# One core, two-layer graph block: the closing chain of the last two bodies by tile on VectorE, other places for three steps

## The chip, the cores and the metric

The kernel runs on one core of one Trainium2 chip. The metric is the device time of one execution in microseconds. TensorE (PE), VectorE (DVE), ScalarE (ACT), GpSimd (POOL) and SyncE (SP, which issues the DMAs) each run their own list of instructions in order, and wait for each other by semaphores.

## The reference

`x` is 128 graphs of 64 nodes with 384 features, `adj` 128 matrices of 64x64, all in float32. First comes an attention layer with 8 heads and a feed-forward part, and a norm of its sum with `x`. Then the graph part, which the change is about:

```python
def layer(h, params):                      # twice
    a = softmax(h @ h.T / sqrt(D))
    delta = a * adj
    attn = delta / (sum(delta, -1) + 1e-10)
    hl, hs, hr = h @ wl.T + b_l, h @ ws.T + b_s, h @ wr.T + b_r
    ctx = (attn * upper) @ hl + diag(attn)[:, None] * hs + (attn * lower) @ hr
    return relu((ctx - mean(ctx)) / sqrt(var(ctx) + 1e-12) * ln_w + ln_b)
out = layernorm(x + layer(layer(x)))       # per graph, over the 384 features
```

## The kernel before

8192 tokens are worked through in 32 steps of 256 tokens (two tiles of 128 tokens, four graphs). `attention_block` runs first and writes its output to the tensor `mid` in HBM; `graph_block` reads it and writes `out`.

`graph_block` is a software pipeline. `body(i, a, f, e, n)` (L1051 on SP, L1161 on TensorE, L1252 on ScalarE, L1370 on VectorE, L1440 on GpSimd) holds layer 0 of step a, layer 1 of step f = a - 1, the end (norm, affine, residual, last norm) of step e = a - 2, and the load of step n. Bodies 0 and 1 are written out, a hardware loop runs 2 to 30, and bodies 31, 32 and 33 are written out. In body 31 a is 31, f is 30, e is 29 and n is None. In body 32 a is None, f is 31, e is 30. In body 33 only e = 31 is left. Each engine does its part of a body in the order of its own `body`.

For one step and layer: TensorE transposes the input into PSUM (L1093), ScalarE copies it out plain (`hT`, for the scores) and rounded (`hT_hi`) (`copy_input`, L1206 in layer 1), GpSimd forms the rest `hT_lo` (`left_input`, L1410). TensorE computes the scores (L1108), VectorE their peaks and shift (L1292, L1294), ScalarE the exponentials (`exps`, L1214), VectorE the attention (`attention`, L1300 to L1320: product with the adjacency, row sum, reciprocal, scaling, upper and lower parts, diagonal and its sum). TensorE forms six products (`products`, L1131): tile t by matrix m, n = 3t + m, with m in the order LATER, EARLIER, ITSELF, nine matmuls each (three terms by three pieces of 128 features). Three banks are used in turn, so product n waits for the bias sum of product n - 3. VectorE adds the bias (`add_biases`, L1333) into `side` or, for ITSELF, into `itself`. TensorE transposes the attention's sides (L1141), ScalarE copies them (L1221), and TensorE forms the contexts (L1155) from sides and `side`. The products come token by token, the contexts graph by graph, so ITSELF is moved across partitions by DMA into `acc` (`move_itself`, L1043, two DMAs for each tile). Then VectorE adds contexts and `acc` times the diagonal (`sum_context`, L1341) and takes statistics (`context_moments`, L1348, L1352). GpSimd turns the variance into a scale and an offset by four small operations (`norm_terms`, L1418 to L1425), one of them a power of -0.5. ScalarE normalises (`norm_context`, L1231).

The end of a step: GpSimd scales and shifts by the rows `ln_w` and `ln_b` (`affine`, L1432 and L1435), VectorE adds the residual (`last_sum`, L1358, with `m_res` loaded at L1057) and takes statistics (L1362, L1367), GpSimd forms scale and offset (`norm_terms`), ScalarE normalises (`last_norm`, L1239), and SP stores both tiles in one DMA (L1071).

SP issues in order, per body: load of the next input, load of the residual of step e, `move_itself` and the adjacency loads, then the store of step e, which waits for ScalarE.

## Time and profile before

| what | value |
|---|---|
| three timed runs | 2334.32, 2329.6, 2334.21 us; median 2334.21 |
| the profiled execution | 2332.24 us |
| its span, first to last instruction | 2330.5 us |
| mean granted TensorE clock | 0.982 |
| busy share: TensorE, VectorE, ScalarE, GpSimd | 96%, 68%, 49%, 28% |
| graph part | first products at 1465 us, then to the end |

The span is the time between the first and the last instruction of the profiled execution; what lies around it is the difference to its time. Busy shares are averages over the whole span. Timelines give start and length in us from the start of the span; consecutive operations of one kind are merged with their count (x2), and overlap where the next starts before the last has ended. The idle time in brackets is that of the engine before the operation, with what ended it.

### The profile page before, as it was taken

The numbers are of one execution on the slowest core, as the hardware profiler recorded it, in microseconds if no ns is written. First come the engines' busy times: TensorE is split into PE (matmuls) and PEld (weight loads), VectorE is DVE, ScalarE is ACT, GpSimd is POOL, SyncE is SP. The second block draws the span as 40 slices with busy tenths as digits, with TensorE's granted clock in tenths as the row PEclk, the third lists the DMA queues.
The fourth block names the chain that finished last, engine by engine and source line by source line (L and its number), as shares of the span: only waits on it lengthen the run. The fifth ranks groups of instructions, "written<-read, shape, count | busy, mean of one in ns | idle before, by whom it ended". The sixth has DMA issues, their size and how long they took to land. (4 is left out here: it accounts for less than half of the span.)

```text
span 2330.5 us, 62415 instructions
## 1 busy us (share of the span) xinstructions
PE 2232.7 (96%) x21760; PEld 2112.6 (91%) x21760; DVE 1582.1 (68%) x3586; ACT 1139.0 (49%) x2748; POOL 655.1 (28%) x868
## 2 busy tenths in 40 slices
PE   4999999999999999999999995799999999999995
PEld 4999999999999999999999995798889888988884
DVE  5666766766766767767756764477777777777774
ACT  4555555555555555555555654243334333433342
POOL 0121221212212212112212211144444444444443
PEclk8999999999999999999999997899999999999998
DMA  5111111111111110110111102222223222322232
GB/s 183 30 43 35 35 43 35 35 43 35 35 47 31 38 47 28 42 43 28 42 43 31 39 29 89 67 80 81 77 75 93 79 77 75 95 77 77 75 86 56
DMA packets 118086, 133.88 MB, mean 57 GB/s; under 512 B 36128, under 2 KB 114336, under 8 KB 117792
## 3 DMA queue, kind: packets, MB, share of 16 engines
q1 hardware_dynamic: 118048, 133.39, 19.7%
q8 instruction: 22, 0.36, 0.1%
q14 instruction: 16, 0.13, 0.0%
HBM read 70.43 MB, written 25.17 MB: 41 GB/s over the span
## 5 line engine op out<-in xcount | busy, mean ns | idle before, releaser
L1131 PE MATMUL g_banks<-g_w_hi,g_hT_hi 128*128 128x384 f32 x1152 | 404.5, 351 | 13.0 <-issue 11.6
L1131 PE MATMUL g_banks<-g_w_lo,g_hT_hi 128*128 128x384 f32 x1152 | 390.2, 339 | 0.0
L1131 PE MATMUL g_banks<-g_w_hi,g_hT_lo 128*128 128x384 f32 x1152 | 389.9, 338 | 0.0
L750 DVE SCALAR_TENSOR_TENSOR gate<-tanh,half 128x256 f32<-128x256 f32 x384 | 197.1, 513 | 282.3 <-ACT tanh L578 281.4
L337 PE MATMUL hidden<-x1T_hi,w_hi 128*128 128x256 f32 x1056 | 305.6, 289 | 2.0 <-DVE x1T_lo L742 2.0
L576 ACT ACTIVATE half<-hidden,col 128x256 f32<-128x256 f32 x352 | 167.4, 475 | 282.1 <-PE hidden L337 281.3
L337 PE MATMUL hidden<-x1T_hi,w_lo 128*128 128x256 f32 x1056 | 296.9, 281 | 0.0
L337 PE MATMUL hidden<-x1T_lo,w_hi 128*128 128x256 f32 x1056 | 295.2, 280 | 0.0
L473 PE MATMUL y<-w_hi,h_hi 128*128 128x384 f32 x768 | 261.3, 340 | 0.0
L473 PE MATMUL y<-w_hi,h_lo 128*128 128x384 f32 x768 | 259.3, 338 | 0.0
L473 PE MATMUL y<-w_lo,h_hi 128*128 128x384 f32 x768 | 258.4, 336 | 0.0
L1131 PEld LDWEIGHTS g_banks<-g_w_hi,g_hT_hi 128*128 128x128 f32 x1152 | 217.7, 189 | 16.3 <-issue 12.6
L1131 PEld LDWEIGHTS g_banks<-g_w_lo,g_hT_hi 128*128 128x128 f32 x1152 | 218.0, 189 | 0.0
L1131 PEld LDWEIGHTS g_banks<-g_w_hi,g_hT_lo 128*128 128x128 f32 x1152 | 217.3, 189 | 0.0
L1333 DVE TENSOR_TENSOR g_side<-g_banks,g_row 128x384 f32<-128x384 f32 x256 | 142.4, 557 | 101.6 <-PE g_banks L1131 100.8
L337 PEld LDWEIGHTS hidden<-x1T_hi,w_hi 128*128 128x128 f32 x1056 | 199.2, 189 | 6.5 <-issue 2.4
L337 PEld LDWEIGHTS hidden<-x1T_lo,w_hi 128*128 128x128 f32 x1056 | 199.5, 189 | 0.0
L337 PEld LDWEIGHTS hidden<-x1T_hi,w_lo 128*128 128x128 f32 x1056 | 199.2, 189 | 0.0
L850 POOL TENSOR_SCALAR power<-power 128x2 f32<-128x2 f32 x64 | 17.0, 265 | 592.8 <-ACT squares L564 592.8
L337 PE MATMUL work<-xT_hi,w_hi 128*128 128x256 f32 x576 | 163.0, 283 | 14.2 <-DVE xT_lo L670 14.2
L756 DVE TENSOR_TENSOR h_lo<-gate,h_hi 128x256 fp32r<-128x256 f32 x384 | 169.2, 441 | 0.2
L578 ACT ACTIVATE tanh<-hidden,col 128x256 f32<-128x256 f32 x352 | 165.6, 471 | 0.0
(150 smaller groups left out, 5375.7 us busy)
## 6 DMA issues: line engine op xcount, KB each, us to landing
g_acc<-g_itself SPq DMA_DIRECT2D x256, 96.0 KB, 2.1
xT_in<-in_xT SPq DMA_DIRECT2D x32, 384.0 KB, 3.1
scratch<-scratch SPq DMA_DIRECT2D x128, 96.0 KB, 2.1
x_in<-in_x SPq DMA_DIRECT2D x32, 384.0 KB, 3.1
mid<-normed SPq DMA_DIRECT2D x32, 384.0 KB, 2.7
g_m_in<-mid SPq DMA_DIRECT2D x32, 384.0 KB, 3.3
g_m_res<-mid SPq DMA_DIRECT2D x32, 384.0 KB, 3.7
out<-g_result SPq DMA_DIRECT2D x32, 384.0 KB, 2.5
```

What stands on the lines that cost most here:

```text
L337: mm = pe.matmul(out, left[u](k), right[w](k), start=(n == 0), stop=(n == len(terms) - 1))
L473: mm = pe.matmul(y[:, t, 0:D], hh[:, c % DEPTH, t * P:(t + 1) * P], ww[:, W2 + c, :], start=(c == 0 and n == 0), stop=(c == FC - 1 and n = ...
L576: act.activation(half[:, c % 2, :], up[c], ACT.Identity, bias=col[:, C_B1 + c:C_B1 + c + 1], scale=0.5)
L578: act.activation(tanh[:, c % 2, :], up[c], ACT.Tanh, bias=col[:, C_B1 + c:C_B1 + c + 1], scale=0.5).then_inc(h_tanh.sem, 1)
L750: dve.scalar_tensor_tensor(out=gate[:, c % 2, :], in0=tanh[:, c % 2, :], scalar=1.0, in1=half[:, c % 2, :], op0=ALU.add, op1=ALU.mult).the ...
L756: dve.tensor_tensor(h_lo[:, c % DEPTH, :], gate[:, c % 2, :], h_hi[:, c % DEPTH, :].bitcast(F32), ALU.subtract)\
L850: pool.tensor_scalar(power[:, :], power[:, :], 1.0 / D, RMS_EPS, ALU.mult, ALU.add).then_inc(ready.sem, 1)
L1131: mm = pe.matmul(banks[:, 3 + n % 3, 0:D], x[:, k, t * P:(t + 1) * P], w[:, r + k, :], start=(q == 0), stop=(q == len(terms) - 1))
L1333: dve.tensor_tensor(dst, banks[:, 3 + n % 3, 0:D], row[:, R_BIAS + l * MATS + m, :], ALU.add)\
```

## The change

It acts on bodies 32 and 33 of the graph part, and moves one step out of body 31.

- ScalarE: `last_norm(29)` moves from the end of body 31 to body 32, behind `exps(1, 31)`. Body 33's `norm_context` and `last_norm` are gone; `close_norm` normalises tile 0 there.
- VectorE, body 32: `left_closing` takes over `hT_lo` of step 31 from GpSimd, ahead of the peaks. The old `last_sum(30)` is cut in two: `sum_last` goes ahead of bias sum 3, `last_moments` behind it.
- Step 31, layer 1 takes its products in the order LATER, ITSELF, EARLIER (`mats`), so ITSELF of the second tile is product 4. TensorE's contexts wait for LATER's bias sum, and for EARLIER's only ahead of the second half.
- VectorE, body 33: `close_context` and `close_sum` for each tile, then `close_norm` for tile 1. GpSimd only raises four variances to the power -0.5 (`power`) and forms tile 0's last offset.
- SP: the residual of step 31 is loaded behind step 31's `move_itself` in body 32 instead of body 33; the last step is stored by tile, in two DMAs.
- GpSimd, body 32: `affine(30)` waits for VectorE's `hT_left`.
- `u_shared` and `u_share` become one signal with two counts a step, in all bodies; operations and their order stay.

The diff; a line of "..." stands for lines left out.

```diff
@@ -905,6 +905,16 @@
...
+def mats(l, j):
+    return (LATER, ITSELF, EARLIER) if l == LAYERS - 1 and isinstance(j, int) and j == STEPS - 1 else (LATER, EARLIER, ITSELF)
+def closing(a, f):
+    return a is None and f is None
 def graph_block(nc, mid, adj, cols, rows, ident, masks, out, stage, piece_in):
@@ -990,8 +1000,7 @@
...
         u_sum = both(sig, "u_sum")
-        u_share = both(sig, "u_share")
-        u_shared = both(sig, "u_shared")
+        u_share = both(sig, "u_share", 2)
         u_diag = both(sig, "u_diag")
...
@@ -1013,6 +1022,7 @@
...
         g_normed = sig("g_normed")
+        variance, closed = sem("variance"), sem("closed")
...
@@ -1037,7 +1047,7 @@
...
             def move_itself(l, j, g):
-                sp.wait_ge(prod_biased[l].sem, prod_biased[l].upto(j, g * MATS + ITSELF))
+                sp.wait_ge(prod_biased[l].sem, prod_biased[l].upto(j, g * MATS + mats(l, j).index(ITSELF)))
                 sp.wait_ge(c_normed[l].sem, c_normed[l].upto(j - 1))
...
@@ -1048,13 +1058,16 @@
...
+            def load_res(e):
+                sp.wait_ge(g_summed.sem, g_summed.upto(e - 1))
+                sp.wait_ge(consts, 1)
+                sp.dma_start(m_res[:, :, :], in_steps[e]).then_inc(res_loaded.sem, 16)
             def body(i, a, f, e, n):
...
                     load_m(n)
-                if e is not None:
-                    sp.wait_ge(g_summed.sem, g_summed.upto(e - 1))
-                    sp.wait_ge(consts, 1)
-                    sp.dma_start(m_res[:, :, :], in_steps[e]).then_inc(res_loaded.sem, 16)
+                if e is not None and not closing(a, f):
+                    load_res(e)
                 if a is not None:
...
@@ -1065,13 +1078,20 @@
...
                     move_itself(1, f, 1)
-                if e is not None:
+                if a is None and f is not None:
+                    load_res(f)
+                if closing(a, f):
+                    sp.wait_ge(g_normed.sem, g_normed.upto(e))
+                    sp.dma_start(out_steps[e][:, 0, :], result[:, 0, :]).then_inc(stored.sem, 16)
+                    sp.wait_ge(closed, 1)
+                    sp.dma_start(out_steps[e][:, 1, :], result[:, 1, :]).then_inc(stored.sem, 16)
+                elif e is not None:
                     sp.wait_ge(g_normed.sem, g_normed.upto(e))
...
             pipeline(sp, body)
-            sp.wait_ge(stored.sem, stored.upto(STEPS - 1))
+            sp.wait_ge(stored.sem, stored.upto(STEPS - 1) + 16)
...
@@ -1116,7 +1136,7 @@
...
                 for n in range(first, end):
-                    t, m = n // MATS, n % MATS
+                    t, m = n // MATS, mats(l, j)[n % MATS]
                     if n >= 3:
...
@@ -1144,10 +1164,15 @@
...
                 pe.wait_ge(sT_copied[l].sem, sT_copied[l].upto(j))
-                pe.wait_ge(prod_biased[l].sem, prod_biased[l].upto(j, MATS + EARLIER))
                 pe.wait_ge(c_summed[1 - l].sem, c_summed[1 - l].upto(j - 2 if l == 0 else latest(j)))
-                pe.sem_inc(passed_pe, 1)
-                for m in range(2):
+                late = mats(l, j)[-1] == EARLIER
+                for m in (LATER, EARLIER):
+                    if m == LATER:
+                        pe.wait_ge(prod_biased[l].sem, prod_biased[l].upto(j, MATS + (0 if late else 1)))
+                        pe.sem_inc(passed_pe, 1)
+                    elif late:
+                        pe.wait_ge(prod_biased[l].sem, prod_biased[l].upto(j, MATS + 2))
+                        pe.sem_inc(passed_pe, 1)
                     for t in range(TILES):
...
@@ -1240,6 +1265,12 @@
...
+            def close_norm(e):
+                act.wait_ge(g_offset.sem, g_offset.upto(e, 2))
+                act.wait_ge(stored.sem, stored.upto(e - 1))
+                act.activation(result[:, 0, :], last[:, 0, :], ACT.Identity,
+                               bias=f_offset[:, 0:1], scale=f_rstd[:, 0:1]).then_inc(g_normed.sem, 1)
             def round_pieces(first, end):
...
@@ -1254,26 +1285,30 @@
...
                     copy_input(1, f)
-                if e is not None:
+                if e is not None and not closing(a, f):
                     norm_context(1, e)
...
                     exps(1, f)
+                if a is None and f is not None:
+                    last_norm(e - 1)
                 if n is not None:
...
                     norm_context(0, a)
-                if e is not None:
+                if closing(a, f):
+                    close_norm(e)
+                elif e is not None and (a is None or n is not None):
                     last_norm(e)
...
         def _(dve):
-            for pair in (u_peak, u_shift, u_near, u_kept, u_sum, u_share, u_shared, u_sided, u_diag, u_own,
+            for pair in (u_peak, u_shift, u_near, u_kept, u_sum, u_share, u_sided, u_diag, u_own,
                          prod_biased, c_summed, c_stats, c_moments):
...
@@ -1305,10 +1340,10 @@
...
                 dve.reciprocal(share[l][:, :], total[l][:, :]).then_inc(u_share[l].sem, 1)
+                dve.wait_ge(u_share[l].sem, u_share[l].upto(j, 0))
+                dve.tensor_tensor(att[l][:, :, :], att[l][:, :, :],
+                                  share[l][:, :, None].broadcast_to([P, TILES, NODES]), ALU.mult).then_inc(u_share[l].sem, 1)
                 dve.wait_ge(u_share[l].sem, u_share[l].upto(j))
-                dve.tensor_tensor(att[l][:, :, :], att[l][:, :, :],
-                                  share[l][:, :, None].broadcast_to([P, TILES, NODES]), ALU.mult).then_inc(u_shared[l].sem, 1)
-                dve.wait_ge(u_shared[l].sem, u_shared[l].upto(j))
                 dve.wait_ge(sT_ready[l].sem, sT_ready[l].upto(j - 1))
...
@@ -1321,7 +1356,7 @@
...
                 for n in range(first, end):
-                    t, m = n // MATS, n % MATS
+                    t, m = n // MATS, mats(l, j)[n % MATS]
                     dve.wait_ge(prod_ready[l].sem, prod_ready[l].upto(j, n))
...
@@ -1351,12 +1386,67 @@
...
-            def last_sum(e):
+            def left_closing(j):
+                dve.wait_ge(hT_rounded[1].sem, hT_rounded[1].upto(j))
+                dve.wait_ge(prod_ready[1].sem, prod_ready[1].upto(j - 1))
+                dve.tensor_tensor(hT_lo[1][:, :, :], hT[1][:, :, :], hT_hi[1][:, :, :].bitcast(F32), ALU.subtract)\
+                    .then_inc(hT_left[1].sem, 1)
+            def close_context(e, t):
+                dve.wait_ge(c_ready[1].sem, c_ready[1].upto(e))
+                dve.wait_ge(i_moved[1].sem, i_moved[1].upto(e))
+                dve.wait_ge(u_own[1].sem, u_own[1].upto(e))
+                dve.scalar_tensor_tensor(out=acc[1][:, t, :], in0=acc[1][:, t, :], scalar=own[1][:, t:t + 1],
+                                         in1=banks[:, 6 + t, 0:D], op0=ALU.mult, op1=ALU.add).then_inc(c_summed[1].sem, 1)
+                dve.wait_ge(c_summed[1].sem, c_summed[1].upto(e, t))
+                dve.bn_stats(stats[1][:, t, :], acc[1][:, t, :]).then_inc(c_stats[1].sem, 1)
+                dve.wait_ge(c_stats[1].sem, c_stats[1].upto(e, t))
+                dve.wait_ge(c_normed[1].sem, c_normed[1].upto(e - 1))
+                dve.sem_inc(passed_dve, 1)
+                dve.bn_aggr(moments[1][:, t, :], stats[1][:, t, :]).then_inc(c_moments[1].sem, 1)
+                dve.wait_ge(c_moments[1].sem, c_moments[1].upto(e, t))
+                dve.tensor_scalar(rstd[1][:, t:t + 1], moments[1][:, t, 1:2], 1.0, CTX_EPS, ALU.mult, ALU.add)\
+                    .then_inc(variance, 1)
+            def close_sum(e, t):
+                dve.wait_ge(g_summed.sem, g_summed.upto(e - 1))
+                dve.scalar_tensor_tensor(out=normed[1][:, t, :], in0=acc[1][:, t, :], scalar=moments[1][:, t, 0:1],
+                                         in1=row[:, R_LNW, :], op0=ALU.subtract, op1=ALU.mult).then_inc(g_scaled.sem, 1)
+                dve.wait_ge(c_offset[1].sem, c_offset[1].upto(e, t))
+                dve.wait_ge(g_scaled.sem, g_scaled.upto(e) + t)
+                dve.scalar_tensor_tensor(out=normed[1][:, t, :], in0=normed[1][:, t, :], scalar=rstd[1][:, t:t + 1],
+                                         in1=row[:, R_LNB, :], op0=ALU.mult, op1=ALU.add).then_inc(g_shifted.sem, 1)
+                dve.wait_ge(g_shifted.sem, g_shifted.upto(e) + t)
+                dve.wait_ge(res_loaded.sem, res_loaded.upto(e))
+                dve.wait_ge(g_normed.sem, g_normed.upto(e - 1))
+                dve.scalar_tensor_tensor(out=last[:, t, :], in0=normed[1][:, t, :], scalar=0.0, in1=m_res[:, t, :],
+                                         op0=ALU.max, op1=ALU.add).then_inc(g_summed.sem, 1)
+                dve.wait_ge(g_summed.sem, g_summed.upto(e) + t)
+                dve.bn_stats(f_stats[:, t, :], last[:, t, :]).then_inc(g_stats.sem, 1)
+                dve.wait_ge(g_stats.sem, g_stats.upto(e) + t)
+                dve.sem_inc(passed_dve, 1)
+                dve.bn_aggr(f_moments[:, t, :], f_stats[:, t, :]).then_inc(g_moments.sem, 1)
+                dve.wait_ge(g_moments.sem, g_moments.upto(e) + t)
+                dve.tensor_scalar(f_rstd[:, t:t + 1], f_moments[:, t, 1:2], 1.0, NORM_EPS, ALU.mult, ALU.add)\
+                    .then_inc(variance, 1)
+            def close_norm(e):
+                dve.wait_ge(g_offset.sem, g_offset.upto(e))
+                dve.wait_ge(stored.sem, stored.upto(e - 1))
+                dve.tensor_scalar(result[:, 1, :], last[:, 1, :], f_moments[:, 1, 0:1], f_rstd[:, 1:2],
+                                  ALU.subtract, ALU.mult).then_inc(closed, 1)
+            def sum_last(e):
                 dve.wait_ge(g_shifted.sem, g_shifted.upto(e))
...
                                          op0=ALU.max, op1=ALU.add).then_inc(g_summed.sem, 1)
+            def last_moments(e):
                 dve.wait_ge(g_summed.sem, g_summed.upto(e))
...
@@ -1368,17 +1458,25 @@
...
             def body(i, a, f, e, n):
-                if e is not None:
+                if closing(a, f):
+                    for t in range(TILES):
+                        close_context(e, t)
+                    for t in range(TILES):
+                        close_sum(e, t)
+                    close_norm(e)
+                elif e is not None:
                     sum_context(1, e)
...
                     add_biases(0, a, 0, 1)
-                if e is not None:
+                if e is not None and not closing(a, f):
                     context_moments(1, e)
...
                     add_biases(0, a, 2, 6)
+                if a is None and f is not None:
+                    left_closing(f)
                 if f is not None:
...
@@ -1387,10 +1485,16 @@
...
                     context_moments(0, a)
-                if f is not None:
+                if a is None and f is not None:
+                    sum_last(e)
+                    add_biases(1, f, 3, 4)
+                    last_moments(e)
+                    add_biases(1, f, 4, 6)
+                elif f is not None:
                     add_biases(1, f, 3, 6)
-                if e is not None:
-                    last_sum(e)
+                if a is not None and e is not None:
+                    sum_last(e)
+                    last_moments(e)
...
@@ -1427,6 +1531,19 @@
...
+            def power(e, k, values, done):
+                pool.wait_ge(variance, k + 1)
+                t = k % TILES
+                pool.tensor_tensor(values[:, t:t + 1], values[:, t:t + 1], half_power[:, t:t + 1], ALU.pow)\
+                    .then_inc(done.sem, 1)
+            def close_offset(e):
+                pool.wait_ge(g_offset.sem, g_offset.upto(e, 0))
+                pool.tensor_tensor(f_offset[:, 0:1], f_moments[:, 0, 0:1], f_rstd[:, 0:1], ALU.mult).then_inc(g_offset.sem, 1)
+                pool.wait_ge(g_offset.sem, g_offset.upto(e, 1))
+                pool.sem_inc(passed_pool, 1)
+                pool.tensor_scalar(f_offset[:, 0:1], f_offset[:, 0:1], -1.0, None, ALU.mult).then_inc(g_offset.sem, 1)
             def affine(e):
...
@@ -1438,17 +1555,25 @@
...
             def body(i, a, f, e, n):
-                if e is not None:
+                if e is not None and not closing(a, f):
                     norm_layer(1, e)
-                if f is not None:
+                if f is not None and a is not None:
                     left_input(1, f)
-                if e is not None:
+                if e is not None and not closing(a, f):
+                    if a is None:
+                        pool.wait_ge(hT_left[1].sem, hT_left[1].upto(f))
                     affine(e)
...
                     norm_layer(0, a)
+                if closing(a, f):
+                    power(e, 0, rstd[1], c_offset[1])
+                    power(e, 1, rstd[1], c_offset[1])
+                    power(e, 2, f_rstd, g_offset)
+                    close_offset(e)
+                    power(e, 3, f_rstd, g_offset)
                 if n is not None:
                     left_input(0, n)
-                if e is not None:
+                if e is not None and not closing(a, f):
                     norm_terms(e, g_moments, f_moments, NORM_EPS, f_rstd, f_offset, g_normed, g_offset)
...
```

## Rows read from the trace of the kernel before

**Rows 1.** TensorE's waits from 1500 us: engine line, waited for: total, times, longest.

```profile
PE g_banks L1108 <- ACT g_hT L1206: 5.3, 1, 5.3
...
PE g_banks L1131 <- DVE g_itself L1333: 1.4, 1, 1.4
```

**Rows 2.** Timeline, ScalarE, body 32: start, us, engine, line, operation, tiles, shapes [idle before].

```profile
2291.33 1.30 ACT L1239 ACTIVATE g_result<-g_last,g_f_offset,g_f_rstd 128x384 f32<-128x384 f32 x2 [4.17 <-POOL g_f_offset L1425]
2292.54 1.45 ACT L1206 ACTIVATE g_hT<-g_banks,g_col 128x256 f32<-128x256 f32 x3
2293.89 1.47 ACT L1206 ACTIVATE g_hT_hi<-g_banks,g_col 128x256 fp32r<-128x256 f32 x3
...
2297.30 0.31 ACT L1214 ACTIVATE g_att<-g_banks,g_shift 128x64 f32<-128x64 f32 x1 [0.76 <-DVE g_shift L1294]
```

**Rows 3.** Timeline, TensorE, bodies 31 and 32.

```profile
2287.89 0.88 PE L1093 MATMUL g_banks<-g_idn,g_normed 128*128 128x128 f32 x6
...
2308.75 1.52 PE L1155 MATMUL g_banks<-g_side,g_sT 64*64 64x384 f32 x16
```

**Rows 4.** Timeline, GpSimd, body 32.

```profile
2292.80 0.71 POOL L1420 TENSOR_TENSOR g_rstd<-g_rstd,g_half_power 128x2 f32<-128x2 f32 x1
...
2294.29 0.22 POOL L1425 TENSOR_SCALAR g_offset<-g_offset 128x2 f32<-128x2 f32 x1 [0.51 <-POOL g_offset L1422]
2295.44 1.80 POOL L1410 TENSOR_TENSOR g_hT_lo<-g_hT,g_hT_hi 128x768 fp32r<-128x768 f32 x1 [0.93 <-ACT g_hT_hi L1206]
```

**Rows 5.** Windows, all engines: stretch, length, busy (count) by engine, granted clock, DMA.

```profile
2294.00:2301.00 7.00, 5.21 (x36) 5.05 (x37) 1.99 (x3) 3.24 (x9) 5.62 (x4) 0.51 0.32 94
```

**Rows 6.** Chain that ended last, in order of time: start us, us, what.

```profile
2275.14 4.78 PE g_banks L1131 x27
...
2297.34 9.70 PE g_banks L1131 x45
```

**Rows 7.** Timeline, VectorE, bodies 32 and 33.

```profile
2291.90 0.41 DVE L1352 BATCH_NORM_AGGREGATE g_moments<-g_stats 128x2 f32<-128x6 f32 x2
...
2302.83 0.28 DVE L1300 TENSOR_TENSOR g_att<-g_att,g_near 128x128 f32<-128x128 f32 x1
...
2305.51 0.55 DVE L1333 TENSOR_TENSOR g_side<-g_banks,g_row 128x384 f32<-128x384 f32 x1
...
2308.86 0.56 DVE L1333 TENSOR_TENSOR g_itself<-g_banks,g_row 128x384 f32<-128x384 f32 x1 [1.22 <-PE g_banks L1131]
2309.33 0.95 DVE L1358 SCALAR_TENSOR_TENSOR g_last<-g_normed,g_m_res 128x768 f32<-128x768 f32 x1
2310.31 1.02 DVE L1362 BATCH_NORM_STATS2 g_f_stats<-g_last 128x6 f32<-128x384 f32 x2
2311.48 0.25 DVE L1367 BATCH_NORM_AGGREGATE g_f_moments<-g_f_stats 128x2 f32<-128x6 f32 x2
2312.55 1.14 DVE L1341 SCALAR_TENSOR_TENSOR g_acc<-g_acc,g_own,g_banks 128x384 f32<-128x384 f32 x2 [0.82 <-issue]
```

**Rows 8.** Timeline, ScalarE, last operation.

```profile
2326.29 1.30 ACT L1239 ACTIVATE g_result<-g_last,g_f_offset,g_f_rstd 128x384 f32<-128x384 f32 x2 [8.12 <-POOL g_f_offset L1425]
```

**Rows 9.** Groups by line and shape, VectorE: line, tiles, count, busy us, mean ns.

```profile
L734 DVE SCALAR_TENSOR_TENSOR res<-res,scale,row 128x384 f32<-128x384 f32 x64 | 39.0, 610 | 0.0
...
L742 DVE TENSOR_TENSOR x1T_lo<-hidden,x1T_hi 128x768 fp32r<-128x768 f32 x32 | 30.7, 958 | 28.5 <-ACT x1T_hi L570 28.5
```

**Rows 10.** Single lines, VectorE from 1500 us: ns min/median/max.

```profile
L1294 DVE TENSOR_SCALAR g_shift<-g_peak x61: 169/171/1478, 1515.2 to 2296.0; 128x2 f32<-128x2 f32 x61
...
L1316 DVE TENSOR_TENSOR g_diag<-g_att,g_mask x62: 280/284/1927, 1503.9 to 2304.5; 128x128 f32<-128x128 f32 x62
```

**Rows 11.** The page's part 6, DMA issues: count, KB, us to landing.

```profile
g_acc<-g_itself SPq DMA_DIRECT2D x256, 96.0 KB, 2.1
...
g_m_res<-mid SPq DMA_DIRECT2D x32, 384.0 KB, 3.7
out<-g_result SPq DMA_DIRECT2D x32, 384.0 KB, 2.5
```

## The prediction, made before the changed kernel was run

> **What bounds the kernel now.** I read the waits of TensorE from 1500 us on first. The graph part runs on TensorE without gaps, apart from the fill and its last two bodies: 5.3 us before the scores of the last step (layer 1, step 31), which wait for ScalarE's copy [rows 1], and then a shorter one before its products, which start at 2297.34 [rows 6]. Nothing that the diff does reaches the loop's arithmetic, so only these two bodies count. The chain in order of time then names the path: product 5's bias sum, the DMA of `itself`, and one serial chain of small operations to the last store. Last, the engines' timelines say who comes late, and why.
>
> In body 32 (a None, f = 31, e = 30) TensorE's input transposes end at 2288.77, but ScalarE starts the copy of them only at 2292.54, because `last_norm(29)` stands ahead of it and waits for GpSimd [rows 2, 3]. The rounded copy ends at 2295.36 [rows 2]; GpSimd's left part (1.80 us) ends at 2297.24 [rows 4], and the products start at 2297.34. The granted clock is 0.51 in that stretch [rows 5], the lower of TensorE's two levels, 1.2 GHz. In the chain 45 products take 9.70 us here, and 27 of an earlier body 4.78, 0.177 each [rows 6]; so the slow clock costs 9.70 - 45 x 0.177 = 1.7 us.
>
> From product 5's bias sum at 2308.86, `itself` needs until 2312.55 to be in `acc` [rows 7]. VectorE was free from 2311.73, so the DMA was last. From 2312.55 to the end of the last ScalarE operation at 2327.59 are 15.04 us, from there to the end of the span 2.9 us [rows 7, 8].
>
> **Part 1, the start of step 31.** `last_norm(29)` is moved behind `exps(1, 31)`. The copy can then start at about 2288.87, 3.67 earlier, and ends 2290.32 (first) and 2291.69 (rounded). Scores start at 2290.37. `left_closing` is now VectorE's: the nearest row for 128x768 is 0.958 us [rows 9]. VectorE is busy until 2292.31 with step 30's moments [rows 7], so the left part runs from 2292.34 to 2293.3, and the products start at 2293.4, 3.9 us earlier. For the clock the bounds are 0 and the 1.7 us of now: gaps of 1.6 and 2.1 us take the place of one of 5.3 and a shorter one, and no row lies between. I carry both; below they differ by 0.4 us only.
>
> **Part 2, what is late next.** If the products were the bound, their end would be about 2293.4 + 54 x 0.177 + 0.2 for the transposes of the sides = 2303.2, 5.6 us before now. But VectorE now has more ahead of the last bias sums, and two things reach into it.
> (a) GpSimd's scaling and shift of `normed` (`affine(30)`), as large as its left part of 1.80 us [rows 4]. Their input follows offset at 2294.51 [rows 4] plus ScalarE's 1.31, so they run about 2295.93 to 2299.7, beside the attention of step 31. VectorE can start attention at bias 1's end, 2297.2 to 2298.9 by the clock. In this trace an operation with two SBUF inputs that met a long GpSimd operation grew from 0.28 to 1.93 us, and the small scaling operation from 0.17 to 1.48 [rows 10]. I take the stall: the first product of attention waits for the first of the two (to 2297.75), the small sum behind it for the second (to 2299.85), and bias sum 2 is through near 2302.0. Attention with bias sum 2 takes 2.68 us to the start of the next operation [rows 7]; without a stall it would be through by 2299.9.
> The Trainium skill ("SBUF — State Buffer", Who interferes with whom) says that a VectorE instruction with two SBUF inputs and a GpSimd one that reads SBUF exclude each other for the whole instruction, by order of issue. By that rule the powers on GpSimd could hold up the closing's sums too, 0.71 us each [rows 4]; the sum doesn't count that.
> (b) `load_res(30)` stands behind the store of step 29 on SP's queue, and that waits for `last_norm(29)`, which now comes behind the normalisation of step 30 and the exponentials: 2294.55 + 1.31 + 0.5 + 1.30 = 2297.65 (0.5 an estimate for two exponentials of 0.31 and their short read-outs, which overlap; 1.30 the normalisation itself) [rows 2]. The residual's DMA is issued at 2298.2 and lands after 3.7 us [rows 11], at 2301.9. `sum_last(30)` has moved ahead of bias sum 3 and waits for it; bias sums 3 to 5 stand behind it on VectorE.
> Both come to about 2302. From there VectorE is the bound: the sum takes 0.87 to the next start, bias 3 0.47, the moments 1.17 and 0.19, bias 4 0.56 [rows 7]. The second `itself` product is now n = 4; its sum ends at 2305.2. Its DMA then takes what it took before, 2312.55 - 2309.42 = 3.13 us. Closing starts at 2308.3 instead of 2312.55: **4.25 us** earlier. With slow products attention starts when GpSimd ends, 2299.65, and with its 2.68 us the sum of step 30 starts at 2302.3, 0.4 us later. The other input, the contexts, is hidden: bias 5 ends at 2305.8, and half of the 1.52 us of contexts [rows 3] is left behind it, 2306.8.
>
> **Part 3, the closing.** Removed: two ScalarE normalisations, GpSimd's scaling and shift (2 x 1.8) and seven of its eight small operations from the path. Added on VectorE, by tile. Context: 0.61 (sum) + 0.55 (statistics) + 0.15 (gap before aggregation) + 0.20 + 0.17, and four handoffs of 0.03: 1.80 us. Sum: two of 0.61 [rows 9], one of 0.55, then 0.55 + 0.15 + 0.20 + 0.17 and six handoffs: 3.02 us. Twice each is 9.64 us. Then GpSimd's last power, 0.71 [rows 4] with 0.09 around it, and VectorE's last scaling of 128x384. No row has that one; between the 0.17 of a tiny one [rows 10] and 0.61 [rows 9] I take 0.5. Powers 0 to 2 and the offset lie beside VectorE's other tile. Sum 10.9 against 15.04: **4.1 us** saved. The last store carries half the bytes: between 2.1 us (96 KB) and 2.5 (384 KB) [rows 11], less some overlap with the first half's store, so 0 to 0.5, and I take **0.3**. `load_res(31)`, behind the `itself` DMAs on SP, lands by 2310.2, before the third sum wants it at 2313: nothing.
> The merged signal of the attention keeps operations and order; only wait values change. I take 0, bounds -0.05 and +0.05 us per body.
>
> Sum: 4.25 + 4.1 + 0.3 = 8.7 us, a span of 2321.8. The profiled execution took 2332.24 with a span of 2330.5, so 1.74 lie around it: **2323.5 us**. The runs of before were 2329.6 to 2334.32 with median 2334.21; the profiled one lies 2 below that median and near the middle of the runs. About 0.2% (4.7 us) is what can be told from no change.
>
> **Rivals.**
> A. TensorE's products stay the bound: no stall by (a), and the residual comes in time. VectorE then sums `itself` at about 2302.3, the DMA lands at 2305.4, and the gain is 3 us larger: 2320.4. For it: the median of the 62 diagonal products stayed at 0.284 us [rows 10], so such stalls are rare in the loop; against it: here both times are worked out to overlap, and the residual's landing alone gives nearly the same 2302. 0.12.
> B. Only the closing pays: VectorE's queue comes later than worked out (a slow residual of 4 us instead of 3.7, both GpSimd operations blocking in full, powers blocking in the closing for 2 x 0.71), and the start moves by 1 instead of 4. Gain 4 to 5 us: 2327.7. 0.22.
> C. Slower. The merged signal `u_share` makes VectorE's waits in the loop depend on 2 x step instead of step, worked out in registers in all 62 attentions. `u_sided` follows them, and TensorE's transposes of the sides wait for that. It takes the gain away from 8.7/62 = 0.14 us per attention on the path, and at 0.3 it gives 2323.5 + 62 x 0.3 = 2342.1. Against it: TensorE lost only 1.4 us to VectorE's sums in the whole graph part [rows 1], so there is cover. 0.03.
> D. The new order doesn't do what it says (the copy of step 31 still late for another signal): the closing's 4.4 alone, 2327.8. In the profile it would look like B, except that ScalarE's copy stays at 2292. 0.05.
>
> **How the numbers follow.** The forecast has 0.58, between 2320.5 and 2326. The range takes in A and B with the spread of single runs, 2317.5 to 2329.5. Faster by over 0.2%: the forecast, A and a good half of B and D, 0.81; within 0.2%: 0.15; slower: C and an unlucky layout, 0.04.
>
> **What would show it.** Part 1: ScalarE's copy for step 31 at 2289, the left part on VectorE 0.96 us long, products near 2293.4; the clock of 2290 to 2300 says which bound holds. Part 2: the sum of step 30 on VectorE released by the DMA of `g_m_res` or by attention that ended late; an attention operation of over 1 us shows (a); VectorE without idle from there to bias sum 5; the last context sum released by the DMA of `g_acc`. Part 3: 10.9 us from the first context sum to the end of the last scaling, and sums of 0.61 that aren't lengthened. Wrong: a closing of over 13 us, a start later than 2311, or another spacing of the bodies before 2288.

## The result and the profile after

Six runs of the changed kernel have a median of 2322.41 us (2321.24 to 2323.62), six of the kernel before 2333.97 (2329.6 to 2334.32). The ratio is 0.9957, 95% interval 0.9946 to 0.9967. The profiled execution took 2323.25 us with a span of 2321.5, against 2332.24 and 2330.5.

Single executions of the versions below differ by up to 7.3 us in what comes before body 32, with nearly the same work there. So everything below is counted from one mark: the start of TensorE's last input transposes of step 31 [rows 3]. It lies at 2287.89 before and at 2287.61 after, so 0.28 of the 9.0 us between the spans lies before the mark.

| us from the mark | before | after | difference |
|---|---|---|---|
| first product of step 31 | 9.45 | 5.39 | -4.06 |
| first context sum of body 33 | 24.66 | 21.02 | -3.64 |
| end of the last normalisation | 39.70 | 31.56 | -8.14 |
| end of the span | 42.61 | 33.89 | -8.72 |

The medians lie 11.6 us apart, the marks say 8.7. A later batch, with 16 runs of the kernel before (2331.59) and five of the changed one (2323.01), has 8.6, so the marks are the better measure.

The last two bodies start like this. Timeline of ScalarE after, which answers to rows 2:

```profile
2288.52 1.48 ACT L1231 ACTIVATE g_hT<-g_banks,g_col 128x256 f32<-128x256 f32 x3 [1.64 <-PE g_banks L1113]
2289.88 1.48 ACT L1231 ACTIVATE g_hT_hi<-g_banks,g_col 128x256 fp32r<-128x256 f32 x3
2294.78 1.31 ACT L1256 ACTIVATE g_normed<-g_acc,g_offset,g_rstd 128x384 f32<-128x384 f32 x2 [3.42 <-POOL g_offset L1529]
...
2296.57 1.30 ACT L1264 ACTIVATE g_result<-g_last,g_f_offset,g_f_rstd 128x384 f32<-128x384 f32 x2
```

Timeline of TensorE after (rows 3), and the waits of TensorE from 1500 us (rows 1: total, times, longest):

```profile
2290.05 0.92 PE L1128 MATMUL g_banks<-g_hT 128*64 128x64 f32 x24 [1.57 <-ACT g_hT L1231]
2293.00 0.41 PE L1151 MATMUL g_banks<-g_w_hi,g_hT_hi 128*128 128x384 f32 x1 [2.04 <-issue]
...
2293.84 0.52 PE L1151 MATMUL g_banks<-g_w_lo,g_hT_hi 128*128 128x384 f32 x1
...
2296.72 0.52 PE L1151 MATMUL g_banks<-g_w_lo,g_hT_hi 128*128 128x384 f32 x1
```

```profile
PE g_banks L1151 <- issue: 2.0, 1, 2.0
...
PE g_banks L1128 <- ACT g_hT L1231: 1.6, 1, 1.6
```

The copy starts 0.04 us after the transposes end, where it was 3.8. The wait of 5.3 us became 1.6, the second one is 2.0. The clock still falls, not at once but after the products' fourth matmul: ten matmuls take 0.52 us each (the rows at 2293.84 and 2296.72 are the first and the last of them) instead of 0.34. The granted clock is 1.00 from 2290 to 2293, 0.50 from 2293.84 to 2297.04 and 0.99 in the 3 us behind it. The window of rows 5, which shows 0.51 before, now shows 0.78:

```profile
2294.00:2301.00 7.00, 7.00 (x34) 7.00 (x33) 3.44 (x7) 3.09 (x8) 3.92 (x4) 0.78 0.32 90
```

VectorE from step 31's rest to the first context sum (rows 7), then GpSimd (rows 4):

```profile
2291.94 0.96 DVE L1392 TENSOR_TENSOR g_hT_lo<-g_hT,g_hT_hi 128x768 fp32r<-128x768 f32 x1
...
2297.98 0.56 DVE L1368 TENSOR_TENSOR g_itself<-g_banks,g_row 128x384 f32<-128x384 f32 x1 [1.74 <-PE g_banks L1151]
2298.45 1.69 DVE L1335 TENSOR_TENSOR g_att<-g_att,g_near 128x128 f32<-128x128 f32 x1
...
2302.09 0.55 DVE L1368 TENSOR_TENSOR g_side<-g_banks,g_row 128x384 f32<-128x384 f32 x1
2302.55 0.95 DVE L1446 SCALAR_TENSOR_TENSOR g_last<-g_normed,g_m_res 128x768 f32<-128x768 f32 x1
...
2305.20 0.53 DVE L1368 TENSOR_TENSOR g_itself<-g_banks,g_row 128x384 f32<-128x384 f32 x1
...
2308.63 0.61 DVE L1400 SCALAR_TENSOR_TENSOR g_acc<-g_acc,g_own,g_banks 128x384 f32<-128x384 f32 x1 [2.44 <-DMA g_acc<-g_itself]
```

```profile
2292.23 0.72 POOL L1522 TENSOR_SCALAR g_rstd<-g_moments 128x2 f32<-128x2 f32 x1 [1.22 <-DVE g_moments L1387]
...
2294.53 0.22 POOL L1529 TENSOR_SCALAR g_offset<-g_offset 128x2 f32<-128x2 f32 x1 [0.51 <-POOL g_offset L1526]
2296.24 1.84 POOL L1549 TENSOR_TENSOR g_normed<-g_normed,g_row 128x768 f32<-128x768 f32 x1 [1.49 <-ACT g_normed L1256]
2298.16 1.84 POOL L1552 TENSOR_TENSOR g_normed<-g_normed,g_row 128x768 f32<-128x768 f32 x1
...
2312.18 0.86 POOL L1537 TENSOR_TENSOR g_rstd<-g_rstd,g_half_power 128x1 f32<-128x1 f32 x1 [1.15 <-DVE g_rstd L1409]
...
2318.09 0.57 POOL L1537 TENSOR_TENSOR g_f_rstd<-g_f_rstd,g_half_power 128x1 f32<-128x1 f32 x1 [1.11 <-DVE g_f_rstd L1432]
```

Three things are to be seen. Attention's first product takes 1.69 us where it took 0.28, and it ends just behind GpSimd's shift (2298.16 + 1.84 = 2300.00). From there to bias sum 4 (2305.20) VectorE waits for no other engine, although TensorE had finished product 4 at 2302.7. And GpSimd's first small operation takes 0.72 instead of 0.19: it met VectorE's `hT_lo` (2291.94 to 2292.90).

The chain of work that ended last, as the profile infers it (start, us, what), runs from that small operation over ScalarE and the store of step 29 to the residual's DMA, which lands at 2302.25, 0.30 us ahead of the sum of step 30:

```profile
2292.23 0.73 POOL g_rstd L1522
...
2298.39 3.86 DMA g_m_res<-mid
```

The closing on VectorE, which took the place of rows 7's last line to rows 8, and the last store on SP's queue:

```profile
2309.28 0.56 DVE L1403 BATCH_NORM_STATS2 g_stats<-g_acc 128x6 f32<-128x384 f32 x1
...
2312.02 0.61 DVE L1415 SCALAR_TENSOR_TENSOR g_normed<-g_acc,g_moments,g_row 128x384 f32<-128x384 f32 x1
2312.73 0.62 DVE L1419 SCALAR_TENSOR_TENSOR g_normed<-g_normed,g_rstd,g_row 128x384 f32<-128x384 f32 x1
...
2317.85 0.15 DVE L1432 TENSOR_SCALAR g_f_rstd<-g_f_moments 128x1 f32<-128x1 f32 x1
2318.69 0.48 DVE L1439 TENSOR_SCALAR g_result<-g_last,g_f_moments,g_f_rstd 128x384 f32<-128x384 f32 x1 [0.69 <-POOL g_f_rstd L1537]
```

```profile
2317.74 0.35 SPq L1085 DMA_DIRECT2D out<-g_result  x1
2319.20 0.34 SPq L1087 DMA_DIRECT2D out<-g_result  x1
```

### The profile page after: what moved, and what is told of

Same layout as the page of the kernel before. It is cut to its first block and busy times, and to the rows that moved or that the text cites. A ratio compares the mean times of both kernels' runs of the same rounds, so it can differ in the third digit from the quotient of the medians.

```text
span 2321.5 us, 62478 instructions
## 1 busy us (share of the span) xinstructions
PE 2232.7 (96%) x21760; PEld 2112.1 (91%) x21760; DVE 1589.9 (68%) x3597; ACT 1138.8 (49%) x2745; POOL 651.6 (28%) x863
```

## Experiments

The marks of all profiled runs, in us from the start of the same transposes. "Slow" counts the matmuls of over 0.5 us among the 54 of step 31's products; "bias sum 1" and "sum of step 30" are the starts of these operations on VectorE; "closing" is the start of the first context sum of body 33.

| run | slow | first product | bias sum 1 | sum of step 30 | closing | span's end |
|---|---|---|---|---|---|---|
| before | 10 | 9.45 | 14.46 | 21.44 | 24.66 | 42.61 |
| after | 10 | 5.39 | 10.37 | 14.94 | 21.02 | 33.89 |
| a0_after | 18 | 5.40 | 11.53 | 14.94 | 21.03 | 33.90 |
| e1_old_closing | 10 | 5.41 | 10.40 | 14.98 | 21.06 | 39.02 |
| e2_norm_first | 14 | 8.57 | 14.17 | 17.34 | 23.38 | 36.18 |
| e3_residual_early | 17 | 5.41 | 11.51 | 14.95 | 20.99 | 33.81 |
| e4_sum_behind | 10 | 5.41 | 10.37 | 17.49 | 20.19 | 33.07 |
| e5_biases_first | 18 | 5.40 | 11.53 | 16.73 | 20.21 | 33.10 |
| e6_affine_short | 10 | 5.40 | 10.37 | 14.75 | 20.86 | 33.68 |
| e7_both_away | 15 | 5.42 | 11.16 | 14.32 | 20.28 | 33.15 |
| e9_left_on_pool | 18 | 8.52 | 14.66 | 17.82 | 24.15 | 36.98 |
| e10_order_back | 17 | 5.40 | 11.50 | 14.93 | 21.36 | 34.17 |
| e11_filler | 0 | 5.40 | 8.80 | 15.05 | 21.03 | 33.89 |
| e12_filler_order | 0 | 5.41 | 8.86 | 15.26 | 18.57 | 31.42 |

The theory: step 31 ends where VectorE's list ends, and that list is held at 14.9 by GpSimd and nearly as late by the residual. The main rival: TensorE's products, with their clock, set the end.

**a0_after**, the changed kernel unchanged.

> The changed kernel once more, beside the others. Both theories expect what it showed: 2322.4 us, closing sums starting 21.0 us after the last transposes of step 31 (2308.63 - 2287.61), and 10.5 us from there to the end of the last scaling.

2323.01 us (2321.43 to 2324.26, 5 runs), ratio 0.9959 (0.9946 to 0.9973). Here 18 matmuls were slow instead of ten, bias sum 1 came 1.16 us later, and the sum of step 30 started at 14.94 all the same: the first evidence against the rival. Attention's first product took 0.52, because it started later and waited for the same end of GpSimd's shift.

**e1_old_closing**, bodies 31 and 32 as changed, body 33 as before. The main line of the edit is below; body 33's waits, the residual's place and the single store go back with it.

```diff
 def closing(a, f):
-    return a is None and f is None
+    return False
```

> Body 33 as in the kernel before (ScalarE's normalisations, GpSimd's scaling and shift, both tiles in one store, the residual of step 31 loaded in body 33); bodies 31 and 32 as changed. Theory: the two parts add up, so the closing takes 15.0 us instead of 10.5 and the last store 2.9 instead of 2.3: 5.1 us slower than the changed kernel, near 2327.5. Rival (the earlier start brings everything, and the shorter closing would have been hidden or given back by the two stores): within 2 us of the changed kernel, 2322 to 2324.

```profile
2310.34 1.14 DVE L1374 SCALAR_TENSOR_TENSOR g_acc<-g_acc,g_own,g_banks 128x384 f32<-128x384 f32 x2 [2.42 <-DMA g_acc<-g_itself]
```

```profile
2324.08 1.30 ACT L1262 ACTIVATE g_result<-g_last,g_f_offset,g_f_rstd 128x384 f32<-128x384 f32 x2 [8.12 <-POOL g_f_offset L1527]
```

The closing takes 2325.38 - 2310.34 = 15.04 us, the tail behind it 2.92; the span ends 5.12 us later than in a0_after, as worked out. Timed: 2328.86 us (11 runs), 5.9 above a0_after in the same batch, ratio to before 0.9986 (0.9977 to 0.9995). So the shorter closing pays in full behind the earlier start; it isn't hidden, and the two stores don't take it back.

**e2_norm_first**, `last_norm(29)` at its old place.

```diff
-                if a is None and f is not None:
-                    last_norm(e - 1)
...
-                elif e is not None and (a is None or n is not None):
+                elif e is not None:
                     last_norm(e)
```

> Last normalisation of step 29 on ScalarE at its old place, ahead of the copy of step 31. The copy then starts at 2292.3 and the products near 2296.1, 3.1 us later than in the changed kernel, at the low clock again; the residual comes early, and GpSimd's scaling and shift is over when attention starts at 2301. Theory (VectorE's queue is the bound from 2302 on): bias sum 2 ends at 2304.2, then sum, bias 3 and moments, bias 4 at 2306.9 to 2307.4, the DMA 2.9: closing at 2310.3, 1.7 us later, near 2324.1. Rival (TensorE's products are the bound): the whole 3.1 us and more for the clock, 2325.5 to 2326.5.

```profile
2304.97 0.28 DVE L1333 TENSOR_TENSOR g_att<-g_att,g_near 128x128 f32<-128x128 f32 x1
...
2313.70 0.61 DVE L1398 SCALAR_TENSOR_TENSOR g_acc<-g_acc,g_own,g_banks 128x384 f32<-128x384 f32 x1 [2.15 <-DMA g_acc<-g_itself]
```

The products start 3.17 us later than in a0_after, the closing 2.35: between the two expectations (1.7, and 3.1 or more). Timed, it is 2326.07 us (6 runs), ratio 0.9972 (0.9959 to 0.9984), which would fit the rival; but these runs spread from 2322.69 to 2328.32. The account closes (against the first profile of the changed kernel): bias sum 1 is 3.80 later, of which attention without a stall (0.28 instead of 1.69) gives back 1.41, and 2.39 is left, against 2.36 measured. The move is worth less than the products gain by it, since it runs attention into GpSimd's work. With the move undone the products do set the start of attention, at 14.65 from the mark with 14 slow matmuls; about 13.4 was expected.

**e4_sum_behind** and **e5_biases_first**, VectorE's order only.

```diff
-                    sum_last(e)
-                    add_biases(1, f, 3, 4)
-                    last_moments(e)
-                    add_biases(1, f, 4, 6)
+                    add_biases(1, f, 3, 6)
+                    sum_last(e)
+                    last_moments(e)
```

and in e5, with the same lines removed:

```diff
+                    add_biases(1, f, 3, 5)
+                    sum_last(e)
+                    add_biases(1, f, 5, 6)
+                    last_moments(e)
```

> VectorE takes bias sums 3, 4 and 5 first and the sum and moments of step 30 behind them. Theory (the sum and the moments of step 30 hold up bias sum 4 and with it the DMA of itself): bias sum 4 ends at 2303.6 instead of 2305.7, the DMA lands at 2306.5, but sum and moments run until 2307.4, so the closing starts there: 1.2 us faster, near 2321.2. Rival (TensorE's products are the bound, the sums only fill its waits): nothing gained, or 0.5 to 2 us lost because sum and moments now stand ahead of the closing.

> VectorE takes bias sums 3 and 4, then the sum of step 30, bias sum 5 and the moments. Theory: bias sum 4 ends at 16.0 from the mark, the DMA lands at 18.9, bias sum 5 ends at 17.5, the moments at 18.9: closing at 18.9, 2.1 us earlier, near 2320.5 to 2321. Rival (contexts or the stores come last): less than 1 us gained.

```profile
2307.86 0.18 DVE L1457 BATCH_NORM_AGGREGATE g_f_moments<-g_f_stats 128x2 f32<-128x6 f32 x1 [0.21 <-issue]
2308.02 0.61 DVE L1400 SCALAR_TENSOR_TENSOR g_acc<-g_acc,g_own,g_banks 128x384 f32<-128x384 f32 x1
```

```profile
2305.86 0.56 DVE L1368 TENSOR_TENSOR g_itself<-g_banks,g_row 128x384 f32<-128x384 f32 x1 [0.77 <-PE g_banks L1151]
...
2307.64 0.56 DVE L1368 TENSOR_TENSOR g_side<-g_banks,g_row 128x384 f32<-128x384 f32 x1 [0.36 <-PE g_banks L1151]
...
2309.81 0.61 DVE L1400 SCALAR_TENSOR_TENSOR g_acc<-g_acc,g_own,g_banks 128x384 f32<-128x384 f32 x1
```

In e4 bias sum 4 starts 2.18 us earlier, and the closing 0.83 earlier, right behind the moments of step 30 (1.2 was expected). In e5 the closing gains 0.82 instead of 2.1: this execution had 18 slow matmuls, and VectorE now waited 0.77 and 0.36 us for TensorE. So the order uncovers the products, and then their clock counts, though the moments of step 30 still come last. Timed, 2323.26 (0.9964, 0.9950 to 0.9978) and 2322.2 us (0.9953, 0.9940 to 0.9967); times can't resolve 0.8 us here.

**e3_residual_early**, **e6_affine_short** and **e7_both_away**: which of two holds the sum of step 30 at 14.94.

In e3, in body 31, ahead of the store of step 29 (and taken out of its place in body 32):

```diff
+                    if a is not None and n is None:
+                        load_res(f)
                     sp.wait_ge(g_normed.sem, g_normed.upto(e))
```

In e6, both operations of `affine(30)` on 8 of the 384 columns, the first of them below; the kernel leaves out the rest of that scaling and shift:

```diff
+                pool.tensor_tensor(normed[1][:, :, 0:8], normed[1][:, :, 0:8],
+                                   row[:, R_LNW, None, 0:8].broadcast_to([P, TILES, 8]), ALU.mult).then_inc(g_scaled.sem, 1)
```

e7 has both edits, and leaves out the same.

> The residual of step 30 is loaded ahead of the store of step 29 on SP's queue, so it lands some 9 us earlier. Marks are counted from the start of the last input transposes of step 31; in the changed kernel the sum of step 30 starts at 14.94 and the closing at 21.0. Theory (the end of GpSimd's shift and the attention behind it set the sum's start, the residual's landing at 14.65 only comes close): both marks unchanged within 0.1. Rival (the residual sets it): the sum starts up to 0.5 earlier and the closing with it.

> GpSimd scales and shifts only 8 of 384 columns of step 30, so it leaves VectorE alone; that part of the computation is left out. Theory: attention's first product takes 0.28 instead of 0.52 to 1.69 and starts where bias sum 1 ends, but the sum of step 30 now waits for the residual, which lands at 14.65 from the mark: sum at 14.65 to 14.75, closing at 20.7 to 20.8, 0.2 to 0.3 earlier. Rival (GpSimd alone was the limit): sum near 13.6, closing near 19.7.

> Both of the last two edits; part of the computation of step 30 is left out. Theory (two entries that come to the same time): only now the sum starts earlier, at 13.6 where the clock rises as early as in the first profile and 14.7 where it rises late, and the closing starts 0.3 to 1.4 earlier, 19.7 to 20.7. Rival (TensorE's products already bind): closing at 21.0.

One execution each (2319.0, 2324.1 and 2325.57 us in the order of the heading), so by the marks. The residual alone: 14.95, nothing. GpSimd alone: attention's first product back at 0.28, but the sum at 14.75, since it waits for the residual. Both: 14.32 and a closing 0.75 earlier, with 15 slow matmuls. Attention then starts right behind bias sum 1 (11.63), and 2.69 us later comes the sum, so here the products are the bound. Each hides the other, to 0.2 us. This is what the forecast had worked out as "both come to about 2302". The two lines are from e6.

```profile
2299.46 0.28 DVE L1335 TENSOR_TENSOR g_att<-g_att,g_near 128x128 f32<-128x128 f32 x1
...
2303.37 0.96 DVE L1446 SCALAR_TENSOR_TENSOR g_last<-g_normed,g_m_res 128x768 f32<-128x768 f32 x1 [1.14 <-issue]
```

**e9_left_on_pool**, `hT_lo` of step 31 on GpSimd.

> The rounded input's rest of step 31 is formed on GpSimd again, behind its four small operations of step 30. Theory: it runs from 7.2 to 9.05 after the mark (VectorE: 4.3 to 5.3), products start at 9.15 instead of 5.4 at the low clock, attention starts at 15 without a stall, and the closing starts near 23.9, 2.9 us later. Rival (this edit only trades a VectorE operation for a GpSimd one, the bound lies elsewhere): within 0.5 of 21.0.

```profile
2288.47 0.21 POOL L1520 TENSOR_SCALAR g_rstd<-g_moments 128x2 f32<-128x2 f32 x1 [1.22 <-DVE g_moments L1387]
...
2290.44 1.81 POOL L1512 TENSOR_TENSOR g_hT_lo<-g_hT,g_hT_hi 128x768 fp32r<-128x768 f32 x1
```

Closing at 24.15, 3.1 us later (2.9 expected); 2322.62 us in one execution, with a mark 3.8 earlier than in the changed kernel's profile. The products start at 8.52, not 9.15: GpSimd's small operation takes 0.21 again. With `hT_lo` off VectorE its stall is gone, also in e2, where `hT_lo` comes later.

**e10_order_back**, `mats` always LATER, EARLIER, ITSELF.

> Products and bias sums of step 31 in the old order, ITSELF last, the rest as changed. Theory: on VectorE's crowded list bias sums 4 and 5 stand 0.45 us apart, so the last one ends at 18.6 instead of 18.1 and the closing starts at 21.5, 0.45 later. Rival (the order is worth the distance of two products on TensorE): 1.6 to 1.8 later, 22.7.

21.36, so 0.33 us later: the new product order is worth a bias sum's distance on VectorE, not a product's on TensorE. One execution, 2325.1 us.

**e11_filler** and **e12_filler_order**, TensorE kept busy; e12 also loads the residual early, as e3, and has the order of e5.

```diff
+            def filler(f, count):
+                pe.wait_ge(prod_biased[1].sem, prod_biased[1].upto(f - 1))
+                for q in range(count):
+                    pe.matmul(banks[:, 3, 0:D], w_hi[:, 0, 0:P], w_hi[:, 1, :], start=(q == 0), stop=(q == count - 1))
```

Eight follow the last input transposes, ten the last scores.

> The changed kernel with 18 matmuls of 128x384 over weights, into a bank that the first product overwrites, in TensorE's two gaps ahead of step 31's products. Theory: the clock stays at 2.4 GHz, the products are spaced by 0.175 from the first on, bias sum 1 ends 1.5 to 2.7 us earlier, but attention then meets GpSimd's scaling and shift from their start to their end, and the closing starts at 21.0 as before, within 0.15. Rival (the slow products set the end): closing at 19.5 or earlier.

> The same matmuls, with the residual of step 30 loaded ahead of the store of step 29, and VectorE's order bias sums 3, 4, sum of step 30, bias sum 5, moments. Theory: GpSimd still holds attention to 14.3, but nothing else is in the way: bias sum 4 ends at 15.9, bias sum 5 at 17.3, the moments and the DMA at 18.8 to 19.0: closing at 19.0, 1.2 us earlier than with the order alone (20.21), 2.0 earlier than the changed kernel; near 2320.5. Rival (extra TensorE work costs its own time, or the contexts come last): 20 or more.

```profile
2288.00:2302.00 14.00, 13.74 (x105) 12.35 (x97) 10.52 (x23) 6.01 (x15) 6.84 (x10) 1.00 0.20 51
```

```profile
2298.08 1.36 DVE L1344 TENSOR_TENSOR g_att<-g_att,g_near 128x128 f32<-128x128 f32 x1
...
2299.80 1.44 DVE L1348 SCALAR_TENSOR_TENSOR g_total<-g_total,g_kept 128x2 f32<-128x2 f32 x1
...
2303.86 0.96 DVE L1455 SCALAR_TENSOR_TENSOR g_last<-g_normed,g_m_res 128x768 f32<-128x768 f32 x1 [0.65 <-issue]
```

```profile
2304.69 0.18 DVE L1468 BATCH_NORM_AGGREGATE g_f_moments<-g_f_stats 128x2 f32<-128x6 f32 x1 [0.21 <-issue]
2304.85 0.61 DVE L1411 SCALAR_TENSOR_TENSOR g_acc<-g_acc,g_own,g_banks 128x384 f32<-128x384 f32 x1
```

The window is from e11, the next three lines too, the last two from e12. In e11 the clock stays at 1.00, no matmul is slow and bias sum 1 comes 2.7 us earlier than in a0_after; the closing starts at 21.03. That settles it against the rival: in the changed kernel the slow clock costs nothing (one execution, 2324.45 us). Attention meets GpSimd twice, 1.36 for the first product and 1.44 instead of 0.16 for the small sum, and the sum of step 30 waits 0.65 for the residual: attention alone would have let it start at 14.4. In e12 the closing starts at 18.57, 2.45 us earlier (2.0 were expected), right behind the moments. It has the lowest median: 2320.34 us median (2317.39 to 2321.67, 5 runs), ratio 0.9948 (0.9935 to 0.9962). Its interval overlaps that of the changed kernel, so the 2.5 us rest on the marks.

## Why the prediction was right, and where it was off

Forecast 2323.5, measured 2322.41; the span from the mark shrank by 8.72 us where 8.7 was the sum. The terms:

- **Start of step 31.** Copy, rest on VectorE (0.96) and first product came within 0.12 us of the forecast, counted from the mark. For the clock the truth lay at the slow end, between 10 and 18 slow matmuls. The forecast had put 0.4 us between its two bounds; e11 shows that it cost nothing.
- **What is late next.** The mechanism stood: (a) the stall by GpSimd, 1.69 us, (b) the residual 0.2 to 0.3 earlier than the sum of step 30, VectorE the bound from there. The term was mis-sized, 3.64 us instead of 4.25. The failed step is "Their input follows offset at 2294.51": GpSimd's small operations were taken at their old duration. They ran into `left_closing` and took 0.53 more, so scaling and shift started at 8.63 from the mark instead of 8.04. ScalarE's normalisations wait for the same operations, so the residual was late by the same step: issued at 10.78 instead of 10.3, and 3.9 us to landing instead of 3.7. Both entries moved, and the sum of step 30 started at 14.94, where 14.1 was forecast, 14.4 with slow products. e9 shows this stall gone where `hT_lo` is elsewhere, and in e2, where it comes later, it is gone too. I had listed what GpSimd does to VectorE, but not what a VectorE operation that I added does to GpSimd. What it cost the closing wasn't tried by itself. The DMA gave back 0.2: 2.9 us instead of 3.13. One reading stands in no row: the 0.87 us from that sum to the next start (rows 7 have 0.98, to an operation on its result); it was 0.87.
- **The closing.** 10.54 us instead of 10.9, so 4.50 saved instead of 4.1. All sums were 0.61, 0.62 and 0.56 as in [rows 9]; the aggregation took 0.18 and the small scaling 0.15, and the next tile's first operation started before the last one's end. The unseen scaling was 0.48 (0.5 taken). e1 confirms the term, 5.12 with the store.
- **The last store.** 0.6 instead of 0.3: from the last normalisation to the end are 2.33 us instead of 2.91. That is outside the forecast's 0 to 0.5: each half landed 1.9 us after its issue, the whole step before 2.4. The first half had been issued 1.5 us earlier.

Two errors of 0.6 and 0.7 with opposite sign make the sum look better than its terms; that part of the agreement is luck. So is some of the rest: the forecast subtracts its sum from the profiled execution, 2332.24; from the median of before, 2334.21, it would have given 2325.5.

The rivals: A would have needed both covers off, GpSimd's work and the residual. Neither was, and with both taken away (e7) the closing gained 0.75 us, not 3. B (start moved by 1) didn't happen, nor D, as ScalarE's copy moved. C didn't either: from 1500 us on TensorE waited 1.6 us for VectorE's bias sums ahead of a product, where it was 1.4 before [rows 1], and the later batch, with medians 8.6 us apart against 8.7 by the marks, leaves nothing for the loop.

On blocking: by the rows above it was GpSimd that waited in the closing. Its power of 128x1 took 0.56 where VectorE was idle, or summing one input from SBUF with one from PSUM, and 0.86 where VectorE's sums of two SBUF inputs ran, while those stayed at 0.61 and 0.62. The Trainium skill ("SBUF — State Buffer", Who interferes with whom) says that the order of issue decides who is blocked; the trace agrees, with VectorE's sum started 0.16 us ahead of the power (2312.02 and 2312.18). The power ended 0.41 us behind the end of that sum, less than the 0.56 it takes alone, so it was lengthened by somewhat less than the whole overlap. The price of 2 x 0.71 us that this rule could have given to the closing wasn't paid.

## What to carry to other kernels

When a step is moved to another engine, look for collisions in both directions: what the old engine does next to the new one's work, and what the new operation does to the small ones still left on the old engine. When two entries come to the same time, removing one gains nothing (e3 0.0, e6 0.2, both 0.7 us); count from a mark near the edit, as executions of the same kernel differ by more than the edit's small terms. And an order of instructions that puts a long sum ahead of the operation that feeds a DMA costs its full length only as long as nothing else is later: the better order alone was worth 0.8 us, and together with products at full clock and an early residual 2.45. Full clock alone and the early residual alone were worth nothing (e11, e3); how the 2.45 divides between the three isn't shown.

## What the runs showed of the hardware

In the changed kernel TensorE had two gaps of 1.6 and 2.0 us, with 0.9 us of small matmuls between them, and the granted clock then fell from 1.00 to 0.50, though not before the products had begun; with the gaps filled (e11) it stayed at 1.00. Of the 54 matmuls 10 were slow in one execution and 18 in another of the same kernel (after and a0_after), which moved the end of the products by 1.1 us. A GpSimd operation on 128x2 values, normally 0.19 us, took 0.72 beside a VectorE subtraction with two SBUF inputs, and one VectorE sum on 128x2 values took 1.44 instead of 0.16 beside GpSimd's shift. Each ended within 0.1 us of the end of the other engine's operation, so most of its length is what was left of that operation when it started.
